# A sparse-attention transformer layer on eight cores: masks, biases and variances moved between engines, and the orders of all engines rewritten

### What is the reference?

```python
mask = adj.astype(jnp.float32) + jnp.eye(n, dtype=jnp.float32)
q = (h @ Wq.T + bq).reshape(n, N_HEADS, D_K)
k = (h @ Wk.T + bk).reshape(n, N_HEADS, D_K)
v = (h @ Wv.T + bv).reshape(n, N_HEADS, D_K)
scores = jnp.einsum('nhd,mhd->hnm', q, k) / jnp.sqrt(jnp.float32(D_K))
scores = jnp.where(mask[None, :, :] == 0, jnp.float32(-1000000000.0), scores)
attn = jax.nn.softmax(scores, axis=-1)
ctx = jnp.einsum('hnm,mhd->nhd', attn, v).reshape(n, D_MODEL)
attn_out = ctx @ Wo.T + bo
h1 = _layer_norm(h + attn_out, ln1_g, ln1_b)
ff = jax.nn.relu(h1 @ W1.T + b1) @ W2.T + b2
h2 = _layer_norm(h1 + ff, ln2_g, ln2_b)
return h2
```

### What does the change do?

- The mask limits and the keys of the list (three small operations per tile) go from VectorE to ScalarE, the near index to GpSimd.
- q and the keys are stored with 33 columns per head: the 33rd holds q·bk on one side and 1 on the other, so that the sum over a head includes the bias term and two additions per tile go away on VectorE.
- The mean and variance of both normalisations: VectorE's pass over the row with its aggregation is replaced by a sum that comes with the addition, and by a squared pass with a sum on ScalarE. The second normalisation of the last tile stays as it was.
- The six bias and gain rows (tail rows) are no longer spread over the partitions by three TensorE products and three ScalarE copies, but by one DMA behind the mask blocks.
- The step orders of all four engines are new. SyncE reads the flag ahead of the last store.

```diff
 TENSOR_STEPS = steps("""
-    qk_over:0 tail_over:0 prefix:0 own_kv:0 list:0 own_q:0 turn:0.0 own_kv:1 own_q:1 own_kv:2 turn:0.1 prefix:1
-    own_q:2 own_kv:3 turn:1.0 spread_T:0 list:1 own_q:3 qx:0 near_k:0.0 turn:0.2 rest_kv:0 spread_T:1 near_k:0.1
-    turn:1.1 near_v:0.0 turn:1.2 near_v:0.1 back:0 near_k:1.0 mxe:0 rest_kv:1 qx:1 ctx:0 prefix:2 near_v:1.0
-    near_v:1.1 near_k:1.1 turn:2.0 list:2 ctxT:0 turn:3.0 near_k:2.0 turn:2.1 back:1 wo:0 near_k:2.1 turn:2.2 mxe:1
-    spread_T:2 rest_kv:2 prefix:3 qx:2 near_v:2.0 list:3 turn:3.1 near_v:2.1 qx:3 ctx:1 h1T:0 spread_T:3 near_k:3.0
-    ff1:0.0 back:2 ctxT:1 near_k:3.1 turn:3.2 mxe:2 wo:1 ff1:0.1 rest_kv:3 ctx:2 ff2:0 ctxT:2 h1T:1 near_v:3.0 back:3
-    wo:2 mxe:3 ff1:1.0 ff1:1.1 near_v:3.1 h1T:2 ctx:3 ff2:1 ctxT:3 ff1:2.0 wo:3 ff1:2.1 h1T:3 flags:0 ff2:2 ff1:3.0
-    ff1:3.1 ff2:3
+    qk_over:0
+    prefix:0 own_kv:0 list:0 own_q:0 own_kv:1 turn:0.0 own_q:1 own_kv:2 turn:0.1 qx:0 own_q:2
+    own_kv:3 prefix:1 spread_T:0 own_q:3 turn:0.2 rest_kv:0 near_k:0.0 near_k:0.1 near_v:0.0 list:1
+    turn:1.1 near_v:0.1 turn:2.0 back:0 turn:1.0 mxe:0 qx:1 near_k:1.0 prefix:2 near_k:1.1 turn:2.1 spread_T:1
+    near_v:1.0 near_k:2.0 turn:1.2 near_k:2.1 ctx:0 list:2 rest_kv:1 near_v:1.1 turn:3.0 spread_T:2 ctxT:0 near_k:3.0
+    back:1 turn:2.2 wo:0 rest_kv:2 mxe:1 qx:2 near_v:2.0 prefix:3 h1T:0 near_v:2.1 list:3 turn:3.1 ctx:1 ff1:0.0
+    ctxT:1 near_k:3.1 back:2 qx:3 ff1:0.1 wo:1 mxe:2 turn:3.2 near_v:3.0 spread_T:3 rest_kv:3 ctx:2 h1T:1 ff2:0 back:3
+    ctxT:2 ff1:1.0 mxe:3 wo:2 ff1:1.1 near_v:3.1 ctx:3 h1T:2 ff2:1 ctxT:3 ff1:2.0 wo:3 ff1:2.1 h1T:3 flags:0 ff2:2
+    ff1:3.0 ff1:3.1 ff2:3
 """)
 SCALAR_STEPS = steps("""
-    tail:0 qk:0 own:0 turn:0.0 square:0.0 own:1 turn:0.1 own:2 turn:1.0 own:3 spread_T:0 qx:0 turn:0.2 rest_kv:0
-    spread_T:1 turn:1.1 turn:1.2 square:3.0 exp_near:0 exp_rest:0 square:3.1 rest_kv:1 qx:1 turn:2.0 ctxT:0 turn:3.0
-    turn:2.1 square:1.0 turn:2.2 spread_T:2 exp_near:1 exp_rest:1 rest_kv:2 qx:2 root1:0 turn:3.1 qx:3 h1T:0
-    spread_T:3 ff1:0.0 ctxT:1 exp_near:2 square:2.0 exp_rest:2 turn:3.2 ff1:0.1 root1:1 rest_kv:3 square:1.1 ctxT:2
-    h1T:1 root2:0 root1:2 exp_rest:3 exp_near:3 ff1:1.0 ff1:1.1 h1T:2 square:2.1 square:0.1 ctxT:3 ff1:2.0 root1:3
-    ff1:2.1 h1T:3 root2:1 ff1:3.0 ff1:3.1 root2:2 root2:3
+    qk:0 square:0.1 keys:0 own:0 own:1 turn:0.0 turn:0.1 qx:0 own:2 spread_T:0 turn:0.2 keys:1 own:3 rest_kv:0
+    square:2.0 square:1.0 turn:1.1 turn:2.0 turn:1.0 exp_near:0 exp_rest:0 qx:1 square:0.0 turn:2.1 square:2.1
+    spread_T:1 keys:2 turn:1.2 rest_kv:1 turn:3.0 spread_T:2 ctxT:0 turn:2.2 exp_near:1 root1:0 rest_kv:2 qx:2
+    exp_rest:1 keys:3 h1T:0 turn:3.1 square:3.1 ff1:0.0 ctxT:1 qx:3 exp_near:2 ff1:0.1 exp_rest:2 turn:3.2 spread_T:3
+    root1:1 rest_kv:3 h1T:1 square:1.1 square:3.0 ctxT:2 exp_near:3 ff1:1.0 root1:2 exp_rest:3 ff1:1.1 root2:0 h1T:2
+    ctxT:3 ff1:2.0 root1:3 ff1:2.1 h1T:3 ff1:3.0 ff1:3.1 root2:1 root2:2 root2:3
 """)
 VECTOR_STEPS = steps("""
-    find:0.0 find:0.1 near_key:0 rest_keys:0 pairs:0 find:1.0 index:0 find:1.1 near_key:1 rest_keys:1 find:2.0 pairs:1
-    bk_score:0 find:2.1 near_key:2 index:1 rest_keys:2 find:3.0 near_prod:0 rest_score:0 place:0 near_score:0 max:0
-    less:0 bk_score:1 less_rest:0 weigh_near:0 weigh_rest:0 find:3.1 ctxn:0 pairs:2 near_prod:1 index:2 rest_score:1
-    place:1 near_score:1 max:1 less:1 near_key:3 bk_score:2 rest_keys:3 less_rest:1 weigh_near:1 pairs:3 norm1:0
-    bk_score:3 weigh_rest:1 nh:0 near_prod:2 index:3 rest_score:2 place:2 ctxn:1 near_score:2 max:2 less:2 less_rest:2
-    near_prod:3 weigh_near:2 norm1:1 weigh_rest:2 near_score:3 nh:1 rest_score:3 place:3 ctxn:2 norm2:0 max:3 norm1:2
-    less:3 less_rest:3 nh:2 weigh_rest:3 weigh_near:3 ctxn:3 norm2:1 flags:0 norm1:3 nh:3 flags2:0 norm2:2 norm2:3
-    norm2b:3
+    find:0.0 find:0.1 near_key:0 rest_keys:0 pairs:0 find:1.0 index:0 bk_score:0 find:1.1 near_key:1 rest_keys:1
+    bk_score:1 find:2.0 pairs:1 find:2.1 near_key:2 rest_keys:2 rest_score:0 near_prod:0 place:0 index:1 near_score:0
+    max:0 less:0 less_rest:0 find:3.0 weigh_near:0 near_prod:1 weigh_rest:0 pairs:2 find:3.1 near_prod:2 index:2
+    ctxn:0 near_score:1 rest_score:1 place:1 near_key:3 max:1 less:1 bk_score:2 rest_keys:3 norm1:0 weigh_near:1
+    bk_score:3 less_rest:1 nh:0 pairs:3 weigh_rest:1 ctxn:1 rest_score:2 index:3 place:2 near_score:2 max:2 less:2
+    near_prod:3 weigh_near:2 less_rest:2 weigh_rest:2 norm1:1 near_score:3 nh:1 ctxn:2 rest_score:3 place:3 max:3
+    less:3 norm1:2 less_rest:3 flags:0 weigh_rest:3 nh:2 norm2:0 weigh_near:3 ctxn:3 norm2:1 norm1:3 nh:3 flags2:0
+    norm2:2 norm2:3 norm2b:3
 """)
 GPSIMD_STEPS = steps("""
-    near:0.0 near:0.1 near:1.0 q_add:0 rest:0 own:0 near:1.1 q_add:1 q_bk:0 q_bk:1 near:2.1 rest:1 bias_x:0
-    rest_prod:0 near:3.0 near:2.0 weigh_own:0 add_rows:0 rest_prod:1 q_add:2 q_add:3 q_bk:2 own:1 rest:2 near:3.1
-    q_bk:3 bias_x:1 weigh_own:1 own:2 add_rows:1 rest_prod:2 rest:3 own:3 bias_b2:0 weigh_own:2 bias_x:2 add_rows:2
-    bias_x:3 rest_prod:3 residual:0 weigh_own:3 residual:1 add_rows:3 residual:2 residual:3 affine:0 affine:1 affine:2
+    near:0.0 near:0.1 q_add:0 q_bk:0 rest:0 q_add:1 near:1.0 q_bk:1 near:1.1 own:0 near:2.0 rest_prod:0 near:2.1
+    q_add:2 rest:1 weigh_own:0 own:1 near:3.0 q_bk:2 add_rows:0 q_add:3 bias_x:0 rest:2 rest_prod:1 bias_x:1 bias_b2:0
+    near:3.1 q_bk:3 weigh_own:1 own:2 add_rows:1 rest_prod:2 rest:3 residual:0 bias_x:2 weigh_own:2 own:3 add_rows:2
+    rest_prod:3 weigh_own:3 add_rows:3 residual:1 residual:2 bias_x:3 affine:0 residual:3 affine:1 affine:2
 """)
 LOADS = steps("""
-    adj:0.0 adj:0.1 wqkv:0 xT:0 adj:1.0 adj:1.1 adj:2.0 adj:2.1 wo:0 x_own:0 adj:3.0 adj:3.1 w1:0 w2:0
+    adj:0.0 adj:0.1 wqkv:0 xT:0 adj:1.0 adj:1.1 adj:2.0 adj:2.1 wo:0 x_own:0 adj:3.0 adj:3.1 tail:0 w1:0 w2:0
 """)
 
...
-    QW = D + H
+    DB = DK + 1
+    QW = H * DB
...
+        def wide(a):
+
+            return a.rearrange("p (h e) -> p h e", e=DB)
...
+            def load_tail(_):
+                sp.dma_start(tail_b[:, :], tail_rows.partition_broadcast(P)).then_inc(tail_in, 16)
...
-            for v in range(T):
+            for v in range(T - 1):
                 store(v)
+            sp.wait_ge(flag_ready, 1)
+            nf = sp.value_load(flag[0:1, 0:1], min_val=0, max_val=1)
+            store(T - 1)
             for i in range(2):
                 sp.wait_ge(out_stored[i], 16 * T // 2)
-            sp.wait_ge(flag_ready, 1)
-            nf = sp.value_load(flag[0:1, 0:1], min_val=0, max_val=1)
...
+            for i in range(2):
+                nc.gpsimd.memset(wide(rest_kv[:, i, 0:QW])[:, :, DK], 1.0).then_inc(pool_const, 1)
+            nc.gpsimd.memset(prod[:, :, 0, :].rearrange("p t (h e) -> p t h e", e=DB)[:, :, :, DK], 1.0).then_inc(pool_const, 1)
...
             def own_product(t):
-                pool.wait_ge(q_added, t + 1)
-                nc.gpsimd.tensor_tensor(prod[:, t, 0, :], prod[:, t, 0, :], QB[:, t, 0:D], ALU.mult).then_inc(own_prod, 1)
+                if t == 0:
+                    pool.wait_ge(pool_const, CONSTS)
+                pool.wait_ge(q_ready, t + 1)
+                nc.gpsimd.tensor_tensor(prod[:, t, 0, :], prod[:, t, 0, :], QB[:, t, :], ALU.mult).then_inc(own_prod, 1)
+                nc.gpsimd.tensor_copy(prod[:, t, 1:3, :].rearrange("p k (h e) -> p k h e", e=DB)[:, :, :, DK],
+                                      wide(QB[:, t, :])[:, :, DK].unsqueeze(1).to_broadcast([P, NEAR, H])).then_inc(own_prod, 1)
...
                     pool.wait_ge(near_ready, t + 1)
+                    nc.gpsimd.tensor_scalar(near_idx[:, t:t + 1], best[:, t, 0:1], 1.0, 0.0, ALU.subtract, ALU.max).then_inc(near_at, 1)
+                    pool.wait_ge(near_at, t + 1)
                     gather(t, 1, near_idx[:, t:t + 1])
...
-                nc.gpsimd.tensor_tensor(rest_prod[:, :], rest_kv[:, t % 2, 0:D], qe[:, t % 2, 0:D], ALU.mult).then_inc(rest_prod_ready, 1)
+                nc.gpsimd.tensor_tensor(rest_prod[:, :], rest_kv[:, t % 2, 0:QW], qe[:, t % 2, :], ALU.mult).then_inc(rest_prod_ready, 1)
...
-            def tail_out(_):
-                for i in range(3):
-                    act.wait_ge(rows_done, 2 + i)
-                    nc.scalar.copy(tail_b[:, 2 * i * D:2 * (i + 1) * D], tail_banks[i]).then_inc(tail_ready, 1)
...
+            def key_limits(t):
+
+                act.wait_ge(ranked, t + 1)
+                nc.scalar.activation(listing[:, t, REST:2 * REST], best[:, t, 1:1 + REST], ACT.Relu, bias=minus1_c[:, 0:1]).then_inc(keyed_ready, 1)
+                nc.scalar.activation(lim[:, t, 1:2], keys[:, t, 0:1], ACT.Identity, scale=LIFT, bias=masked_c[:, 0:1])
+                nc.scalar.activation(lim[:, t, 2:SLOTS + 1], best[:, t, 0:SLOTS - 1], ACT.Identity, scale=LIFT, bias=masked_c[:, 0:1]).then_inc(lim_ready, 1)
...
-                nc.scalar.copy(rest_kv[:, t % 2, :], src).then_inc(ring_read, 1)
```

(126 more changed lines are left out.)

37 lines of the change are left out of this document (17 added, 20 removed).

### What does the profiler show before the change?

One profiled execution on the slowest core, in us unless ns is written; L12 is line 12 of the kernel. 1 busy time (PEld: TensorE's weight loads), 2 busy tenths in 40 slices (PEclk: granted clock), 3 DMA queues, 4 the chain that ended last, 5 costly groups with the idle time before them and its releaser, 6 DMA issues.

```text
span 116.8 us, 1554 instructions; the slowest of 8 cores (112.6 to 116.8 us)
## 1 busy us (share of the span) xinstructions
PE 87.7 (75%) x412; PEld 63.3 (54%) x412; DVE 69.8 (60%) x217; ACT 52.4 (45%) x135; POOL 47.6 (41%) x69
## 2 busy tenths in 40 slices
PE   0619709997847866892858998999999998999400
PEld 0113105662525445480734776968898896899200
DVE  2034583686998179993788998786762554040420
ACT  3102410085314134940563545875868967437200
POOL 4001202056821725676209927757045703910400
PEclk9999999999999999999999999999999999999975
DMA  3999999999999721993011002000000000010020
GB/s 46 295 245 251 330 334 344 321 324 298 321 262 238 226 77 36 314 344 122 0 45 51 0 3 45 0 6 0 0 0 0 0 6 0 20 70 0 6 98 8
DMA packets 3713, 14.85 MB, mean 127 GB/s; under 512 B 626, under 2 KB 1650, under 8 KB 2420
## 3 DMA queue, kind: packets, MB, share of 16 engines
q1 hardware_dynamic: 2976, 13.11, 35.8%
q0 software_dynamic: 576, 1.57, 5.6%
q10 hardware_dynamic: 148, 0.02, 0.2%
HBM read 14.17 MB, written 0.52 MB: 126 GB/s over the span
## 4 chain that ended last, share of the span: by engine, by line
DMA 40%; PE 34%; DVE 8%; SPq 5%; issue 4%; ACT 2%; POOL 1%; DVEq 0%; POOLq 0%
DMA adjb<-in_adj 29%; PE ps L1081 12%; PE ps L1068 11%; DMA work<-in_x,raw 8%; PE ps L1014 3%; DMA work<-in_x,idx 3%; SPq L306 3%; PE ps L1051 2%; DVE raw L654 2%; PE ps L1007 1%; PE ps L986 1%; DVE st L791 1%; SPq L312 1%; PE ps L997 1%; POOL work L386 1%
## 5 line engine op out<-in xcount | busy, mean ns | idle before, releaser
L654 DVE FIND_INDEX8 raw<-ones,adjb 128x8 uint32<-128x2056 int32 x8 | 18.4, 2294 | 0.0
L500 ACT ACTIVATE work<-adjb 128x2048 uint8<-128x2048 int32 x8 | 15.3, 1916 | 0.1
L1068 PE MATMUL ps<-h1T,w 128*128 128x128 f32 x128 | 15.3, 276 | 0.0
L1068 PEld LDWEIGHTS ps<-h1T,w 128*128 128x128 f32 x128 | 15.1, 192 | 0.2
L386 POOL DMA_INDIRECT work<-in_x,raw x4 | 4.2, 1052 | 18.2 <-DVE raw L654 17.9
L528 ACT COPY work<-ps 128x256 f32<-128x256 f32 x12 | 4.5, 376 | 15.4 <-PE ps L986 15.3
L986 PE MATMUL ps<-ident,work 128*128 128x128 f32 x24 | 5.0, 290 | 8.1 <-DMA work<-in_x,raw 4.0
L943 PE MATMUL ps<-wqkv,xTs 128*128 128x512 f32 x16 | 9.4, 718 | 0.0
L986 PEld LDWEIGHTS ps<-ident,work 128*128 128x128 f32 x24 | 2.9, 147 | 11.9 <-DMA work<-in_x,raw 5.2
L386 POOL DMA_INDIRECT work<-in_x,near_idx x4 | 4.1, 1017 | 12.5 <-DVE near_idx L674 9.1
L997 PE MATMUL ps<-wqkv,work 128*128 128x256 f32 x32 | 8.4, 386 | 0.8 <-ACT Vs L512 0.7
(11 more groups left out here) (136 smaller groups left out, 190.8 us busy)
## 6 DMA issues: line engine op xcount, KB each, us to landing
adjb<-in_adj SPq DMA_DIRECT2D x8, 1024.0 KB, 21.7
w<-in_w1T SPq DMA_DIRECT2D x1, 1024.0 KB, 7.2
w<-in_w2T SPq DMA_DIRECT2D x1, 1024.0 KB, 11.3
wqkv<-in_wqkvT SPq DMA_DIRECT2D x1, 768.0 KB, 13.9
xTs<-in_xT SPq DMA_DIRECT2D x1, 512.0 KB, 15.5
xr<-in_x_own SPq DMA_DIRECT2D x1, 512.0 KB
out_rows<-ob SPq DMA_DIRECT2D x4, 128.0 KB, 1.7
wo<-in_woT SPq DMA_DIRECT2D x1, 256.0 KB
```

Source lines behind the costliest of these rows:

```text
L500: nc.scalar.activation(junk, adjb[:, i * UW:i * UW + HALF], ACT.Square, accum_out=sq[:, i:i + 1]).then_inc(squared, 1)
L654: nc.vector.max_index(raw[:, t, b * FOUND:(b + 1) * FOUND], ones8[:, :], adjb[:, i * UW:(i + 1) * UW]).then_inc(found, 1)
L1068: ins = nc.tensor.matmul(dst[:, j * P:(j + 1) * P], w1[:, k, c * P:(c + 1) * P], h1T[:, k, :], start=(k == 0), stop=(k == KD - 1))
```

### What were the times without the change?

| | us |
|---|---|
| time, median of 3 (lowest to highest) | 117.6 (117.56 to 117.83) |
| time of the profiled execution | 118.64 |
| its span, slowest core (1) | 116.8 |
| spans of the 8 cores | 112.6 to 116.8 |
| busy: TensorE / VectorE / ScalarE / GpSimd | 87.7 / 69.8 / 52.4 / 47.6 |
| share of the chain that ended last: DMA / PE / DVE | 40% / 34% / 8% |

### What did the forecast say?

Mask loads bound the kernel until about 42 us, TensorE from 68 us; gains lie between. 2.4 + 0.6 + 0.3 - 0.6 = 2.7 us off 117.6 gives 114.9 us, range 112.6 to 117.2.

### What happened to the run time?

Change in run time: +1.8%.

| | before | changed |
|---|---|---|
| time, median (lowest to highest), us | 117.69 (117.56 to 117.83) | 120.03 (119.53 to 124.79) |
| ratio to before, 95% interval | | 1.018 (1.012 to 1.025) |
| profiled execution: time / span of its slowest core | 118.64 / 116.8 | 119.53 / 117.8 (core 4) |
| busy TensorE / VectorE / ScalarE / GpSimd, us | 87.7 / 69.8 / 52.4 / 47.6 | 84.0 / 62.2 / 59.3 / 49.3 |

The kernel became slower by 1.8%, about 2.1 us (2.3 us between the medians), although TensorE and VectorE have less to do. In some executions a few cores take longer than the rest (in the one of 124.79 us core 0 took 123.1 us and the others at most 116.6), and every ratio in this document leaves such runs out. In the profiled pair the difference is only 0.9 us.

The account below looks back on a forecast made before the run.

Parts of the forecast that it names:

- the vanished products for the tail rows: Before the middle stage: three TensorE products go away, but they ran while TensorE waited for weights; credited with 0.
- two more ScalarE passes per normalisation: Both normalisations: ScalarE's added passes were taken as about even with VectorE's work on that path; 0.
- The wait for tile 2's first gather: Between 42 and 68 us: the new GpSimd order issues this gather earlier, so TensorE's 2.40 us wait goes; gain 2.4 us.
- the two gathers together: Between 42 and 68 us: 2.4 us for tile 2's first gather and 0.6 us for rest gathers starting earlier.
- VectorE's relief: Before the last tile's list: VectorE loses keys and limits, rest gathers start earlier; 0.6 of a 1.26 us wait.
- The flag: At the kernel's end: reading the flag ahead of the last store was credited with 0.3 us.
- The 0.6 us held against the change: GpSimd's extra index step per second gather and copy per tile, and more tail-row bytes behind the masks; loss 0.6 us.
- The other side: From 68 us: work on ScalarE and GpSimd holds up ring copies, 0.5 us per tile, 119.6 us; slower had chance 0.15.

### Why was the prediction wrong?

It forecast 114.9 us, a gain of 2.7 us; the measured time is 120.0 us, slower by 1.8% (1.2 to 2.5%) and outside the range. Two things that it didn't price cost almost 5 us together; they turned the gain into a loss.

**The main cause: idle time of TensorE behind which its clock is halved.** The prediction looked for waits of TensorE that the change removes (2.40 us at 55.6 us) and took it that the new orders don't add others. The new TensorE order puts the turn of tile 0's rest gather ahead of the near keys and values of that tile. This gather lands at 34 to 37 us, so TensorE is idle for 4.5 us on the slowest core and for 3.6 to 5.9 us on all eight, where the slowest core of the kernel before had work (it did this turn at 37.9 us without a wait). Between 36 and 42 us its granted clock then is 0.50, that is the lower of its two levels, 1.2 GHz; four products take 3.78 us instead of 1.98, and it is 5.65 us from the turn to the rest product, and with it to the second gather of tile 2, instead of 3.54. With five products of no use in the hole, and nothing else changed, the clock stayed at 1.00 on all eight cores and the kernel took 117.05 us, 0.997 of the kernel before instead of 1.018: this alone is about 2.5 us. The Trainium skill, "TensorE: Matmul & The Clock Gate", section "The HAM clock gate", says that the array's clock is gated by how busy it has recently been, between 1.2 and 2.4 GHz; the traces agree, with 0.50 behind the hole and 1.00 with the hole filled. The kernel before wasn't free of such falls (0.72 from 36 to 42 us on its core 0, where the same four products took 3.58 us), but that core ended at 112.6 us and didn't set the time. The prediction had set the vanished products for the tail rows at 0, and that isn't refuted: they ran before 15 us, and in both kernels the first own projection takes 3.76 us at its start of 17.9 us.

**The second cause: ScalarE's chain at the end.** The prediction called two more ScalarE passes per normalisation even with what VectorE did, 0. That held where ScalarE's steps kept their old order: there it was 5.57 us from the last 16 products to the last output pass, against 5.52 before. But the new ScalarE order also moved the second normalisation of tile 1 behind the last feed-forward copies, next to that of tile 2, at 2.3 us each; the last output pass waits for tile 2's. The distance grew from 5.5 to 7.7 us on every core. With the one step moved back it is 5.6 us; together with the unused products the kernel took 0.977 (0.966 to 0.988) of the time before, against 0.997 for the unused products alone, so this costs about 2.3 us.

**The wait for tile 2's first gather: right, but the gain wasn't kept.** Its issue moved from 46.2 to 33.7 us, and the 2.40 us wait at 55.6 us is gone from the slowest core. The last 16 products began at 105.77 us at the latest before and at 105.91 us in the changed kernel, so nothing of it is left there. With the unused products they began at 102.97 us at the latest, 2.8 us earlier than before, near the 3.0 us (2.4 and 0.6) that the prediction had put on the two gathers together, although three of eight cores then wait 2.0 to 3.4 us at 55.5 us for tile 3's first gather. How much of these 2.8 us is due to which of the changes wasn't measured.

**VectorE's relief: put on the wrong rows.** The prediction took the list keys and limits of the last tile at 0.77 and 0.71 us, and 0.6 us off the 1.26 us wait at 61.19 us. That wait is for tile 2's rest gather, which had been issued at 57.54 us; the two instructions run at 61.87 and 62.62 us and can't shorten it. In tile 0 the same two take 0.17 us each; in the last tile they ran beside GpSimd's gather issue and additions and were stretched. VectorE's busy time did fall by 7.6 us, but the last rest gather is issued at 71.9 us, against 69.7 before. The 0.6 us that was put on this was not there.

**The flag: probably under-sized.** 0.3 us was put on reading it ahead of the last store; alone in the kernel before it gave 0.9 us (0.993, 0.989 to 0.998), with 0.3 at the lower end of the interval.

**The 0.6 us held against the change** (GpSimd's added steps and the tail rows as a DMA) wasn't measured by itself. With the old orders (and one bias addition moved) all moved operations and the early flag read together took 119.38 us, 0.9% more than before, while the flag read alone took 0.7% less; by this the moved operations cost about 1.6%, 1.9 us, and more than the 0.6 in those orders.

**The other side** was named as ring copies held up in the full stage from 68 us, with 119.6 us. The time was near by luck, the mechanism was not: TensorE is busy for 26.5 of 27 us there, as it was for 26.3. The losses lay before that stage and after it.

In sum: with both losses undone the changed kernel is at 0.977 of the kernel before, or 115.0 us on a base of 117.7. That this is near the forecast of 114.9 us doesn't confirm the forecast's sum: it is the time of another kernel, with products of no use added, and several terms of the sum were off, in both directions.

### What carries over to other kernels?

When an order is rewritten, walk TensorE's list against the landing times of its gathers. Here one step that waited 4.5 us for a DMA was followed by 6 us at half the clock, and the clock alone was worth about 2.5 us. The work that had stood before it was two places further on, but moving it back left shorter waits and a clock of 0.66 to 0.82, so look at what the moved work leaves behind as well. Then look at what each engine does behind the last large product: a step with slack of its own put there made the end of this kernel 2.2 us longer, nearly its full duration of 2.3 us. A duration taken for the sum from one row should be compared with the same instruction in the other tiles, as a neighbour engine may have stretched it, and the row must come before the wait that it is to shorten.

### What did the runs show of the hardware?

- **Work of no use can make a kernel faster.** 4.5 us of unused products in a wait made the kernel about 2.5 us faster; what changed behind them was the clock, 1.00 instead of 0.50. Shorter waits go with a lower clock in some places and not in others: with single waits of 2.45, 1.30 and 1.49 us in the kernel with the near keys moved forward it was 0.66 to 0.82 from 36 to 56 us, a wait of 2.82 us on core 4 of the kernel before goes with 0.58 from 42 to 48 us, and the slowest core before had waits of 2.06 and 2.40 us at 1.00.
- **The granted clock doesn't show every slow stretch.** The first four 128x512 products take 3.76 us at 17.9 us, in both kernels, and later ones 1.88 us, while the clock is shown as 1.00 in both places.
- **VectorE instructions stretch beside GpSimd.** These two rows of the kernel before are the same instruction, in tile 0 and in tile 2, where GpSimd issues a gather from 37.50 to 38.54 us:

```profile
17.36 0.17 DVE L687 TENSOR_SCALAR listing<-best 128x14 fp32r<-128x14 f32 x1
...
38.11 0.40 DVE L687 TENSOR_SCALAR listing<-best 128x14 fp32r<-128x14 f32 x1
```

  In the last tile it took 0.77 us, beside a gather issue from 61.53 to 62.53 us. In the changed kernel, where it is gone from VectorE, the small product that places the rest scores takes 1.00 us at 60.01 us, while GpSimd does two additions, and 0.27 us at 71.02 us, while GpSimd is idle. The Trainium skill, "GPSIMD Engine Reference", section "Specifications", says that GpSimd shares its SBUF interface with VectorE and that instructions with two SBUF inputs or in a two-port mode contend; these rows agree, with 1.00 against 0.27 us.
- **A register load ahead of a store instead of behind it** was worth 0.9 us (0.3 to 1.3) at the end of this kernel, measured alone.
